# Short products of constants put into TensorE's waits, in four blocks of a recurrent network

### What does this kernel compute?

```python
def block(h, p):
    wk, w1, b1, w2, b2, gg, gb, wf1, bf1_, wf2, bf2_, lg, lb = p
    r = _retention(h, wk)      # k, q, v; tril(q k^T), divided by row sums; times v
    m = r @ w1 + b1
    a, gate = jnp.split(m, 2, axis=-1)
    m = a * jax.nn.silu(gate) @ w2 + b2
    m = _groupnorm1(m, gg, gb) # mean and variance over tokens and features
    y = m + h
    f = jax.nn.gelu(y @ wf1 + bf1_, approximate=False) @ wf2 + bf2_
    return (_layernorm(f + y, lg, lb), None)
out, _ = jax.lax.scan(block, x, params)
...
s = _L3_attn_ref(xn, ...)
g = _silu(_L3_ffn_ref(xn, ...))   # an attention, independent of s
```

```python
alpha = jnp.exp(log_alpha)
beta = jnp.sqrt(1.0 - alpha ** 2 + 1e-06)
xs = beta * jax.nn.sigmoid(inp) * xh
h = _rglru_scan(alpha, xs)
out = jnp.einsum('nth,dh->ntd', jax.nn.gelu(gate, approximate=False) * h, W_out)
```

### Which lines change?

A helper `keep_warm` issues `count` products of the constants `m.mean` and `m.ident` into 128 columns of a PSUM bank that nobody reads at that time. Nothing waits for them and they signal nothing. They are issued in the layer norms, ahead of the waits for `squared` and `root_ready`; in the gating phase of the first block, behind waits for `inverted` and `beta_ready`; in `gated_sum`; and in the last block ahead of the steps of a unit. There `warm(u - 1, n)` issues something in units 2 and 3 alone, `warm(u, n)` in units 1, 2 and 3.

```diff
--- before.py
+++ after.py
@@ -91,6 +91,12 @@
 
 def inverse_root(m, root, raised):
     return m.nc.gpsimd.tensor_tensor(root, raised, m.minus_half.broadcast_to([P, root.shape[-1]]), ALU.pow)
+
+
+def keep_warm(nc, m, bank, count):
+
+    for _ in range(count):
+        nc.tensor.matmul(m.psum[:, bank, 0:P], m.mean, m.ident, start=True, stop=True)
 
 
 def layer_norm(nc, m, src, dst, gamma=None, beta=None, tag="ln", groups=1, loads=None, gated_into=None):
@@ -120,12 +126,14 @@
         def _(pe):
             for h in range(pieces):
                 nc.tensor.matmul(ps[:, h, 0:wide], mean, piece(src, h), start=True, stop=True).then_inc(mean_ready, 1)
+            keep_warm(nc, m, 6, 2)
             for h in range(pieces):
                 pe.wait_ge(squared, h + 1)
                 for t in range(wide // P):
                     at = slice(h * wide + t * P, h * wide + t * P + P)
                     last = nc.tensor.matmul(ps[:, 2 + h, groups * t:groups * t + groups], sq[:, at], average, start=True, stop=True)
                 last.then_inc(var_ready, 1)
+            keep_warm(nc, m, 6, 5)
             for h in range(pieces):
                 pe.wait_ge(root_ready, h + 1)
                 for t in range(wide // P):
@@ -201,9 +209,11 @@
         def _(pe):
             for h in range(pieces):
                 nc.tensor.matmul(ps[:, h, 0:wide], m.mean, piece(src, h), start=True, stop=True).then_inc(mean_ready, 1)
+            keep_warm(nc, m, 6, 3)
             for h in range(pieces):
                 pe.wait_ge(squared, h + 1)
                 nc.tensor.matmul(ps[:, 4 + h, 0:wide], m.mean, piece(sq, h), start=True, stop=True).then_inc(var_ready, 1)
+            keep_warm(nc, m, 6, 9)
 
         @block.scalar
         def _(act):
@@ -362,6 +372,12 @@
                     pe.wait_ge(conv_step, 8)
                     nc.tensor.matmul(ps[0:HC, bank, :], w("w_gates1", col, HC, HC), conv[0:HC, 1, cols(b)],
                                      start=False, stop=True).then_inc(gates_product, 1)
+            for half in range(2):
+                pe.wait_ge(inverted, half + 1)
+                keep_warm(nc, m, 0, 6)
+            for half in range(2):
+                pe.wait_ge(beta_ready, half + 1)
+                keep_warm(nc, m, 0, 5)
             pe.wait_ge(gated, 1)
             nc.tensor.matmul(ps[:, OUT_BANK, :], w("w_out0", rows=HC), gate[0:HC, 0, :], start=True, stop=False)
             pe.wait_ge(gated, 2)
@@ -1782,6 +1798,10 @@
             fetch(sp, m, "block2", block2_loads(m, ins))
             fetch(sp, m, "experts", expert_loads(m, ins))
 
+        @block.tensor
+        def _(pe):
+            keep_warm(nc, m, 0, 8)
+
         @block.scalar
         def _(act):
             for rows, late in SHIFTS:
@@ -2630,7 +2650,12 @@
         for layer in range(RETAIN_LAYERS):
             derive(layer)
         pe.wait_ge(derived_copied, RETAIN_LAYERS)
+        def warm(u, count):
+            if u >= 1:
+                keep_warm(nc, m, 4, count)
+
         for u in range(U):
+            warm(u - 1, 4)
             project(u)
             fill(u, "project")
             score(u)
@@ -2639,20 +2664,27 @@
             fill(u, "weigh")
             spread_inverse(u)
             fill(u, "spread_inverse")
+            warm(u - 1, 2)
             gate(u)
             fill(u, "gate")
+            warm(u - 1, 5)
             narrow(u)
             fill(u, "narrow")
+            warm(u - 1, 2)
             group_mean(u)
             fill(u, "group_mean")
+            warm(u, 2)
             group_variance(u)
             fill(u, "group_variance")
+            warm(u, 8)
             widen(u)
             fill(u, "widen")
             join(u)
             fill(u, "join")
+            warm(u, 1)
             token_variance(u)
             fill(u, "token_variance")
+            warm(u, 4)
             spread_root(u)
             fill(u, "spread_root")
```

### What does the profiler show before the change?

The page is one execution under the profiler, slowest core; times in us unless marked ns, Lnnn a source line. Parts: engine busy times, 40 slices in busy tenths (PEclk is TensorE's granted clock), DMA queues, the critical chain, the costliest instruction groups (busy, mean ns, idle before and its releaser), DMA issues. The chain is left out here.

```text
span 1218.8 us, 22125 instructions; the slowest of 8 cores (1210.9 to 1218.8 us)
## 1 busy us (share of the span) xinstructions
PE 950.8 (78%) x7374; PEld 616.8 (51%) x7374; DVE 887.5 (73%) x2248; ACT 719.0 (59%) x1933; POOL 618.5 (51%) x503
## 2 busy tenths in 40 slices
PE   6368987888998998898898777767677666887865
PEld 3135665676675675566567442333343334745533
DVE  3749878979978887888995447999999993232112
ACT  2339876687786887887777435555555552354222
POOL 0357656747747636655683004888787883000000
PEclk9669998999999999999999965766766765778777
DMA  5013110320320320311011060000000000000000
GB/s 161 0 46 109 40 47 21 116 73 18 113 69 16 111 78 14 109 40 47 23 41 41 1 222 1 1 1 1 0 1 1 1 1 1 1 1 1 0 1 5
DMA packets 15807, 47.88 MB, mean 39 GB/s; under 512 B 2768, under 2 KB 3280, under 8 KB 14672
## 3 DMA queue, kind: packets, MB, share of 16 engines
q1 hardware_dynamic: 15696, 46.48, 12.1%
HBM read 28.25 MB, written 0.13 MB: 23 GB/s over the span
## 5 line engine op out<-in xcount | busy, mean ns | idle before, releaser
L1219 POOL TENSOR_TENSOR slabs<-slabs 128x384 f32<-128x384 f32 x96 | 77.3, 826 | 172.3 <-DVE slabs L1045 172.3
L2166 POOL TENSOR_SCALAR slabs<-slabs 128x512 f32<-128x512 f32 x64 | 126.0, 1969 | 70.4 <-DVE slabs L2135 70.4
L983 ACT ACTIVATE slabs<-slabs 128x96 f32<-128x96 f32 x384 | 138.2, 362 | 10.0 <-DVE slabs L1120 9.6
L93 POOL TENSOR_TENSOR slabs<-slabs,constants 128x4 f32<-128x4 f32 (+3 forms) x22 | 19.5, 888 | 241.3 <-DVE slabs L2809 110.1
L1977 PE MATMUL psum<-constants,slabs 128*128 128x128 f32 x288 | 66.5, 377 | 86.3 <-POOL slabs L2169 83.6
L1232 POOL TENSOR_TENSOR slabs<-slabs 128x512 f32<-128x512 f32 x96 | 121.5, 1294 | 20.8 <-DVE slabs L1098 12.0
L1232 POOL TENSOR_TENSOR slabs<-slabs,weights 128x512 f32<-128x512 f32 x96 | 124.9, 1330 | 3.2 <-DVE slabs L1106 3.2
L1977 PEld LDWEIGHTS psum<-constants,slabs 128*128 128x128 f32 x288 | 44.0, 189 | 119.4 <-POOL slabs L2169 110.7
L2135 DVE MAX8 slabs<-annex 128x8 f32<-128x272 f32 x256 | 99.2, 429 | 0.0
L939 ACT ACTIVATE slabs<-psum 128x512 f32<-128x512 f32 x96 | 56.2, 596 | 65.5 <-PE psum L764 65.3
L2169 POOL TENSOR_TENSOR slabs<-slabs 128x512 f32<-128x512 f32 x64 | 81.3, 1270 | 5.3
(11 more groups left out here) (459 smaller groups left out, 2452.3 us busy)
## 6 DMA issues: line engine op xcount, KB each, us to landing
slabs<-slabs SPq DMA_DIRECT2D x48, 192.0 KB, 2.6
slabs<-F1A SPq DMA_DIRECT2D x3, 2176.0 KB, 11.3
annex<-F1A SPq DMA_DIRECT2D x3, 2176.0 KB, 10.9
slabs<-slabs SPq DMA_DIRECT2D x48, 128.0 KB, 2.5
slabs<-S SPq DMA_DIRECT2D x4, 645.0 KB, 10.9
slabs<-slabs SPq DMA_DIRECT2D x36, 64.0 KB, 2.1
weights<-M SPq DMA_DIRECT2D x1, 2048.0 KB, 13.7
slabs<-F1F SPq DMA_DIRECT2D x3, 580.5 KB, 4.3
```

The lines of the kernel that those rows point to most:

```text
L983: last = nc.scalar.activation(probs[u % 2][n // 4][:, n % 4, :], masked[:, n, :], ACT.Exp, bias=shifts[:, n:n + 1], accum_out=denom[:, n:n ...
L1219: nc.gpsimd.tensor_tensor(own, own, scale, ALU.mult).then_inc(probs_ready, 1)
L2166: nc.gpsimd.tensor_scalar(kept[n % 2], scores[slot], tops[:, slot, TOPK - 1:TOPK], None, ALU.is_ge).then_inc(kept_ready, 1)
```

### How fast was the old version?

| what | us |
| --- | --- |
| median of 3 runs | 1225.81 (1221.82 to 1226.91) |
| the profiled execution | 1220.66, span 1218.8 |
| PE busy | 950.8 (78% of the span) |
| DVE busy | 887.5 (73%) |
| ACT busy | 719.0 (59%) |
| POOL busy | 618.5 (51%) |
| spans of the 8 cores | 1210.9 to 1218.8 |
| mean granted clock of TensorE, core 3 | 0.840 |

### What happened to the run time?

Faster: a run takes 1.0% less time than it did.

| | before | with the change |
| --- | --- | --- |
| median of 5 runs, us | 1225.45 (1221.82 to 1226.91) | 1212.86 (1211.75 to 1263.92) |
| ratio, 95% interval | | 0.9899 (0.9878 to 0.9920) |
| the profiled execution, us | 1220.66 | 1212.16, span 1210.2 |
| PE busy, us | 950.8 | 984.0 |
| spans of the 8 cores, us | 1210.9 to 1218.8 | 1203.2 to 1210.2 |

The change saves 12.6 us between the medians, 1.0%. Two lines of the page of the kernel with the change, in 40 slices: the busy share of TensorE and its granted clock.

The account below looks back on a forecast made before the run. The prediction took the last block's chain of units, with TensorE's own time on the path at a changing clock, as the bound. Last block -6, gating -1.5 and norms +3 gave about -4.5 us: 1221 us, range 1211 to 1229.

Parts of the forecast that it names:

- The last block: Last block's units: short products ahead of waits raise the clock of the products behind them; counted as 6 us saved.
- the gaps: Last block's waits: eight added products (2.1 us) fit inside 2.90 us, four (1.1 us) inside 1.62 us, free at full clock.
- Its prices for the products behind them: Last block: a widening and a projection could lose about 1.7 and 1.0 us, by the ratio of two eight-pass timings.
- Its full list: Last block: three widenings, the last of half width, two projections and their followers; 8 to 9 us if all comes true.
- The eight passes behind the twenty one-column products: Last block, units two and three: no filler near these passes, so their 2.2 us stays luck as before.
- The first block's gating: First block's gating phase: a 2.08 us product about 1 us shorter, a little more in the norm behind; 1.5 us saved.
- The norms: Layer norms: five products overrun a 0.18 us idle time, partly repaid by a higher clock behind; 3 us net cost.
- The strongest way to the other side: Clock stays down, fillers take 0.5 us each and overrun gaps, norms lose fully: about 1233 us; slower given 0.13.

### Why was the prediction right on the side and on the range, and too small in its sum?

The forecast was 1221 us in a range of 1211 to 1229, from a sum of -4.5 us. The kernel took 1212.86 us against 1225.45, -12.6 us, ratio 0.9899 (0.9878 to 0.9920). The side was right and the time lies in the range, 1.9 us above its low end. But the likeliest outcome named was a change within 0.5% (0.45), and the saving was 1.0%, nearly three times the sum. The traces show 10.2 us of it on the median core: 9.6 in the last block, 0.9 in the first block's gating, and nearly nothing, gained or lost, in the norms.

**The cause.** The gain is the granted clock of TensorE in the last block, from unit one's widening on. There each unit is one chain, and TensorE's part of it runs at either of two levels. Before, the granted clock over the last 95 us was 0.738 on the median core; with the change it was 0.932, and on the slowest core 1.00 over its last 84.5 us. The stretch from unit one's widening to the end became 9.6 us shorter on the median core. With the products of the last block alone the kernel took 1214.94 us, ratio 0.9910 (0.9888 to 0.9932), and the stretch gave 9.3 us. With all products but those, the stretch took its old time on six cores and 6.1 us more on two, and the clock of the median core over the last 95 us was 0.738 again. With each added product cut to one column, which leaves their number, their places and nearly their duration as they were, that clock was 0.734, the stretch took 2.6 us more than before, and the kernel took 1237.86 us, ratio 1.0089 (1.0068 to 1.0111). It is the clock that the products raise, and not the filled gaps, that is worth the time. The Trainium skill, "TensorE: Matmul & The Clock Gate", Part 1, says that "the default state is throttled, and activity releases the throttle"; the two levels in this trace (eight passes of 128x512 in 4.6 or in 2.40 us) and the rise with the added products agree with it. In the one-column kernel TensorE was busy for 84% of the last 95 us, against 79% with the change, and its clock did not rise.

**The last block was counted at 6 us and gave 9.6.** This is the term that was mis-sized. The prediction priced the gaps rightly: the eight products (2.03 us) fit into the 2.90 us wait ahead of the widening, and four (1.06 us) fit ahead of the projection. Its prices for the products behind them were near too: the three widenings went from 3.78, 3.55 and 2.07 us to 1.98, 1.98 and 1.13, 4.3 us in all, and the two projections from 2.07 to 1.12 us each. Its full list came to 8 to 9 us. It then counted 6 and gave no reason for what it took off; with the gaps filled, the clock stayed up for nearly all of the stretch. What follows these products with no wait was in the list but not priced singly: in unit two a projection with its second product and the scores behind it went from 5.5 to 3.0 us.

**The eight passes behind the twenty one-column products were called luck, and are.** Nothing is added just ahead of them. Before, they took 4.6 us in unit two and 2.40 us in unit three on all eight cores. With the change they took 2.40 us in both units on cores 3 and 7. On the other six they took 3.6 to 4.0 us in unit two, and on five of these 4.6 us in unit three, 2.2 us longer than before. On those five the passes of the two units together cost about 1.3 us more than before.

**The first block's gating was counted at 1.5 us and gave 0.9.** The product that sets the end of the block took 2.08 us before; with the change it takes 1.13 us, as TensorE's timeline of core 3 has it (ten passes of filler ahead of the last wait, then the two output products):

```profile
45.72 1.38 PE L99 MATMUL psum<-constants 128*128 128x128 f32 x10 [1.27 <-ACT slabs L420]
46.94 1.02 PE L382 MATMUL psum<-slabs,weights 96*128 96x512 f32 x2
49.33 1.13 PE L384 MATMUL psum<-slabs,weights 96*128 96x512 f32 x2 [1.37 <-DVE slabs L486]
```

**The norms were counted as a cost of 3 us, and that step failed in kind.** The overrun is there: five products ahead of a wait that had 0.19 us of idle time take 2.48 us at half clock (the prediction's 2.4 us should by its own price, 0.27 us at full clock, have been 2.7), and the norm's last VectorE step comes 2.2 us later on most cores. But at the end of the next stage it is paid back: in the last norm the first projection begins 13.95 us after the norm's first product, against 14.16 us. It is the clock that pays it back. With the added products cut to one column the norms end as late, but the stage behind the first returns nothing, and the last norm with its next stage comes to 2.25 us lost. What follows can't be added up as a term. With the norms' products alone the kernel was slower, ratio 1.0038 (1.0020 to 1.0056), and the loss arose in the last block's unit zero, where nothing is added: on the slowest core two gate products there took 2.08 and 1.53 us in place of 1.12 and 1.02. With the products of the gating phase and the gated sum added to those of the norms, unit zero lost nothing (0.06 us). With the rest of the change present, leaving these products out did not help: 0.9922 (0.9908 to 0.9937) without, 0.9899 (0.9878 to 0.9920) with them. That earlier products shift the moments at which the clock falls and rises in unit zero is read from the traces, and was not tested by itself; in what way those moments are set is left open, and so is why the kernel without the norms' products was the slower one.

**The strongest way to the other side**, the clock staying down while the fillers overrun their gaps, at 1233 us, did not come about in the change. The one-column kernel comes near it: its clock stayed at 0.734, eight products took 3.55 us in a wait of 2.90 us, and the ratio of 1.0089 is 1236 us on this base. But only 2.6 us of its loss arose in the last stretch, where these gaps are; 13.6 us stood before it, 6.3 of them at the begin of the last block's norm.

### What carries over to other kernels?

Where a chain alternates between TensorE and short steps elsewhere, look at its granted clock and at the same instruction's duration in two units: 4.6 us against 2.4 us here was time on the path, and a wait in front of it that is longer than a few short products is a place to raise it at no cost. Size the products to the wait at the low clock too (0.5 us each here, 0.25 at the high one), and look at what they do to the clock and not at the busy share. Count what follows a raised product without a wait, not only that product; and measure products in other phases together with the rest, since the norms' alone lost 0.4% and with the others lost nothing.

### What did the runs show of the hardware that was not expected?

- Products of one column kept TensorE as busy as those of 128 (0.24 us each against 0.25 at the high clock) but did not bring the clock up: on the median core 0.734 with a busy share of 84% over the last 95 us, against 0.932 with 79%.
- Two cores that run the same program in the same execution differ by where their clock falls. With the change, cores 3 and 7 lost over 4 us in unit zero (between 1080 and 1090 us) that the other six did not lose there: from 1080 to 1092 us their granted clock was 0.50, and on cores 4 and 5 it was 0.88 and 0.92. They kept the eight passes of unit three at 2.40 us, where five of the others took 4.6. The slowest core, which is the metric, was core 3.
